# First attention of an eight-core kernel: value summaries and value fold moved in TensorE's order, filler products added

## The diff under test

TensorE computes the value summaries straight behind the key summaries, ahead of the query fold, and the value fold ahead of the first batch's scores instead of behind the second's. VectorE places the values straight behind the keys, ScalarE takes the folded values back ahead of the first exponential, and the folded values are turned one batch sooner. Sixteen filler products are added: six ahead of the wait for the averaged sums, five at the end of each of the first two batches' score steps.

```diff
--- before.py
+++ after.py
@@ -217,6 +217,7 @@
                 last.then_inc(S["turned"], 1)
                 p.keep_running(bank[VALUES], 4)
             pe.wait_ge(p.weights_loaded, 16 * len(p.weights_a))
+            p.keep_running(bank[VALUES], 6)
             quarter = lambda banks, j: bank[banks[j // 4]][:, j % 4 * P:j % 4 * P + P]
 
             def summaries(k, n):
@@ -227,12 +228,12 @@
             pe.wait_ge(S["averaged"], 1)
 
             summaries("wk", KEYS)
+            summaries("wv", VALUES)
             pe.wait_ge(S["wq_folded"], 1)
             pe.wait_ge(S["placed"], 1)
             for j in range(PAIRS):
                 last = nc.tensor.matmul(quarter(QK, j), w["wqT"][:, j, :], w["kbd"][:, j, :], start=True, stop=True)
             last.then_inc(S["qk_folded"], 1)
-            summaries("wv", VALUES)
 
             def fold_values():
                 pe.wait_ge(S["placed"], 2)
@@ -286,13 +287,14 @@
                     last = nc.tensor.matmul(bank[OUT[b % 2]][:, t * P:(t + 1) * P], tokens, vo[:, b, :], start=True, stop=True)
                 last.then_inc(S["out"], 1)
 
+            fold_values()
             for n in range(B + DEEP):
                 if n < B:
                     score(n)
                 if n == 1:
-                    fold_values()
-                if n == 2:
                     turn_values()
+                if n in (0, 1):
+                    p.keep_running(bank[SCORE[2]], 5)
                 if n >= DEEP:
                     attend(n - DEEP)
                 if DEEP - 1 <= n < B + DEEP - 1:
@@ -364,13 +366,12 @@
                     last = a(vo[:, 4 * n:4 * n + 4, :], bank[VO_TURN[n]][:, :].rearrange("p (b d) -> p b d", b=4), ACT.Copy)
                 last.then_inc(S["vo"], 1)
 
+            take_values_back()
             for n in range(B + DEEP):
                 if n < B:
                     act.wait_ge(S["shifted"], n + 1)
                     a(s[n % RING], s[n % RING], ACT.Exp, scale=HD0 ** -0.5).then_inc(S["exped"], 1)
                 if n == 1:
-                    take_values_back()
-                if n == 2:
                     take_values()
                 b = n - DEEP + 1
                 if 0 <= b < B:
@@ -470,6 +471,7 @@
                 last.then_inc(S["placed"], 1)
 
             place(0, bank[KEYS], w["bk"], kbd4)
+            place(1, bank[VALUES], w["bv"], vbd4)
             dve.wait_ge(S["qk_folded"], 1)
             v.tensor_copy(qk_by_pair[:, :, 4:8, :], by_batch(QK[1])).then_inc(S["qk"], 1)
 
@@ -500,8 +502,6 @@
             for n in range(B + DEEP):
                 if n < B:
                     shift(n)
-                if n == 0:
-                    place(1, bank[VALUES], w["bv"], vbd4)
                 if 1 <= n <= B:
                     invert(n - 1)
                 if n >= DEEP:
```

## The program it belongs to

```python
def _L0_attn_ref(x, Wq, bq, Wk, bk, Wv, bv, Wo, bo):      # x: 8 x 512 x 128, normed
    ...
    summary = ((end_sum - prev_sum) / jnp.maximum(lengths, 1.0)).astype(x.dtype)
    q = (x @ Wq + bq).reshape(b, t, HEADS, HEAD_DIM).transpose(0, 2, 1, 3)
    k = (summary @ Wk + bk).reshape(b, -1, HEADS, HEAD_DIM).transpose(0, 2, 1, 3)
    v = (summary @ Wv + bv).reshape(b, -1, HEADS, HEAD_DIM).transpose(0, 2, 1, 3)
    ...
    scores = jnp.where(allowed[None, None], scores, -jnp.inf)
    attn = jax.nn.softmax(scores, axis=-1)
    out = jnp.einsum('bhtc,bhcd->bhtd', attn, v)
    out = out.transpose(0, 2, 1, 3).reshape(b, t, inner)
    return out @ Wo + bo
```

## Baseline

| | us |
|---|---|
| time, median of 3 runs | 337.17 |
| lowest, highest | 337.14, 337.74 |
| span of the profiled execution, slowest core | 336.9 |
| spans of the eight cores in it | 330.5 to 336.9 |
| TensorE busy in the span | 268.4 (80%) |
| VectorE busy | 223.4 (66%) |
| ScalarE busy | 127.7 (38%) |

### One profiled run, no edit

How to read it: one execution, slowest core, us unless ns; L and a number is a source line. 1 busy time by engine, 2 the same in 40 slices (tenths; PEclk the granted TensorE clock), 3 DMA queues, 4 the chain that set the end, 5 groups by cost and what they waited for, 6 DMA issues and landing times. The chain is left out here.

```text
span 336.9 us, 4277 instructions; the slowest of 8 cores (330.5 to 336.9 us)
## 1 busy us (share of the span) xinstructions
PE 268.4 (80%) x1413; PEld 178.0 (53%) x1413; DVE 223.4 (66%) x616; ACT 127.7 (38%) x242; POOL 65.8 (20%) x74
## 2 busy tenths in 40 slices
PE   8876898999966667878799999675887998976840
PEld 3343798988743434545457664343554555433440
DVE  2677244799983998989878654594896562035751
ACT  1298016444521324343453223220125457714310
POOL 2100006245700570000000000057432211100200
PEclk9999678999999699999999999997897999979795
DMA  6988994000000000000000000047667000000001
GB/s 181 316 168 228 252 330 169 2 0 3 0 0 1 0 2 1 0 0 0 2 0 2 0 2 0 1 105 162 140 158 173 17 2 4 1 2 0 0 1 37
DMA packets 15547, 20.74 MB, mean 62 GB/s; under 512 B 3584, under 2 KB 9744, under 8 KB 15520
## 3 DMA queue, kind: packets, MB, share of 16 engines
q1 hardware_dynamic: 14160, 18.98, 21.2%
q10 hardware_dynamic: 1360, 1.45, 1.8%
HBM read 13.80 MB, written 0.26 MB: 42 GB/s over the span
## 5 line engine op out<-in xcount | busy, mean ns | idle before, releaser
L90 PE MATMUL bank<-ballast 128*128 128x512 bf16 x146 | 37.9, 413 | 1.4 <-POOL ballast L173 1.4
L807 PE MATMUL bank<-XT_high,own_w_high 128*128 128x512 f32 x64 | 35.3, 552 | 3.2 <-PEq L157 3.2
L869 ACT ACTIVATE own_ffn_silu<-bank 128x512 f32<-128x512 f32 x32 | 18.7, 597 | 44.7 <-PE bank L807 44.7
L1330 DVE TENSOR_REDUCE own_la_latent_peak<-bank 128x1 f32<-128x512 f32 (+3 forms) x44 | 26.8, 637 | 12.0 <-PE bank L1177 11.5
L817 PE MATMUL bank<-own_ffn_product,own_w_raw 128*128 128x512 f32 x64 | 33.8, 614 | 0.1
L1289 ACT ACTIVATE own_la_prob<-bank 128x512 f32<-128x512 f32 (+1 forms) x44 | 23.2, 559 | 16.2 <-PE bank L1199 10.5
L930 DVE TENSOR_TENSOR own_ffn_product<-own_ffn_silu,bank 128x512 f32<-128x512 f32 x32 | 21.7, 682 | 11.4 <-DVE XB L917 5.7
L1174 PE MATMUL bank<-own_la_stack 96*128 96x512 f32 (+3 forms) x64 | 21.0, 403 | 7.3 <-DMA own_la_stack<-own_la_parts 5.5
L90 PEld LDWEIGHTS bank<-ballast 128*128 128x128 bf16 x146 | 15.2, 106 | 20.0 <-issue 6.9
L807 PE MATMUL bank<-XT_high,own_w_low 128*128 128x512 f32 x64 | 25.7, 401 | 0.0
L807 PE MATMUL bank<-XT_low,own_w_high 128*128 128x512 f32 x64 | 25.5, 399 | 0.0
(11 more groups left out here) (322 smaller groups left out, 580.1 us busy)
## 6 DMA issues: line engine op xcount, KB each, us to landing
own_w_raw<-in_ffn_w SPq DMA_DIRECT2D x8, 768.0 KB, 15.9
own_la_stack<-own_la_parts SPq DMA_DIRECT2D x20, 128.0 KB, 2.6
own_la_stack<-Z SPq DMA_DIRECT2D x20, 128.0 KB, 2.4
X<-in_x SPq DMA_DIRECT2D x8, 256.0 KB, 6.8
w_wqT<-in_wqT SPq DMA_DIRECT2D x1, 512.0 KB, 7.0
w_wk<-in_wk SPq DMA_DIRECT2D x1, 512.0 KB, 5.9
w_wv<-in_wv SPq DMA_DIRECT2D x1, 512.0 KB, 7.3
w_wo<-in_wo SPq DMA_DIRECT2D x1, 512.0 KB, 7.8
```

Source lines behind the costliest of these rows:

```text
L90: self.nc.tensor.matmul(bank[:, :], self.ballast[:, 0:P], self.ballast[:, :], start=True, stop=True)
L807: last = nc.tensor.matmul(o[:, :], matrix[of_weight][:, e, c * P:(c + 1) * P], p.XT_parts[of_token][:, :], start=(i == 0), stop=(i == len( ...
L869: a(silu[n % 2][:, :], bank[n % PAIRS_UP * 2][:, :], ACT.Silu).then_inc(S["silued"], 1)
L1330: v.tensor_reduce(peak[:, heads[0]:heads[0] + n, t], bank[banks[j % len(banks)]][:, 0:n * nk].rearrange("p (h k) -> p h k", h=n), AX, ALU. ...
```

## A guess before measuring

TensorE's queue was taken to bound the path to the first scores, VectorE the batches from 67 to 93 us; -3.3 +0.35 -1.7 -1.4 -0.8 +2.6 = -4.2 us gave 333.0 us, range 331.3 to 335.8.

## On the chip

The kernel now needs 1.7% less time.

The changed kernel takes 331.7 us (median of 4 runs, 331.28 to 332.73) beside 337.46 us for the kernel before in the same comparison: 5.76 us less, a ratio of 0.9829 with a 95% interval of 0.9801 to 0.9858. In the profiled executions the slowest core went from 336.9 to 329.5 us, the median of the eight cores' spans from 332.85 to 328.55 us. A program on all eight cores sometimes runs in a slower state (356.69 us beside 337.38 for the kernel before, with granted clocks of 0.80 to 0.83 on one die), and the ratios leave such executions out.

A forecast was written before the change was run, and what follows sets the result against it.

The forecast's parts named there:

- The path runs through TensorE, and the query fold's 3.75 us fall to 2.05 with the clock up: First scores queue on TensorE behind query fold and value summaries; the fold at full clock was to give -1.7 us.
- The value summaries leave TensorE 3.3 us earlier than before: Behind the query fold, the value summaries' old place: TensorE free of them 3.3 us earlier, 40.89 to about 44.2.
- They cost 0.35 us ahead of the fold: Value summaries ahead of the query fold: 1.97 us, about 1.6 filling the wait for placed keys, so +0.35 us.
- The values come back a batch sooner and end a wait of 1.4 us: Ahead of the first turned attention: TensorE's 1.38 us wait for the values goes, entered as -1.4 us.
- Scores at a lower clock are worth 0.8 us: Scores before VectorE's fourth batch: about 0.8 us of running at a lower clock was to go, -0.8 us.
- The ten fillers between batches add 2.6 us: Filler products on TensorE between batches: +2.6 us, taken from 1.03 us for four.
- The sum, -4.2 us: All terms up to the start of VectorE's fourth batch: -3.3 +0.35 -1.7 -1.4 -0.8 +2.6 = -4.2 us.
- What VectorE's fourth batch gains, the end gets: Batches from 67 to 93 us, VectorE 90% busy and bounding: an earlier fourth batch should bring the end equally forward.
- The other side: the clock falls all the same and the end comes at 338.8 us: Clock falls at 37 us, query and value folds 3.75 us each, fillers double, end near 338.8 us; chance of slower 0.06.

## Afterwards

### Why the prediction was right, and which of its terms were off

The kernel was forecast at 333.0 us (331.3 to 335.8), 4.2 us less than before; it measured 331.7 us, 5.76 us less. The mechanism that was named held: closed waits, the clock kept up, a shorter queue on TensorE. That the sum came so close is in part luck: it was read from one core, and on that core the same terms as measured give 6.8 us, while the slowest core of the timed runs gained less.

The main cause: before the change TensorE waited 1.74 and 1.64 us ahead of the first scores and 1.38 us among the first batches. In the second of these waits or just behind it its granted clock fell to half on all eight cores, and on seven it fell again in the third or just behind it. The change cuts the first wait to 0.35 us and ends the other two, and the clock stays up on all eight. From the start of the first key summary to the start of the fourth batch's peak on VectorE a core now takes 19.38 to 19.40 us; before it took 23.27 to 26.49 us.

That the waits bring the falls is shown by opening them one at a time. With both of the first two open the clock fell on 8 of 8 cores; with only the first open (new order, six fillers left out) on 8 of 16; with only the second open (old order, six fillers added) on 6 of 8; with both closed on none of 24. With the wait for the values open it fell there on 19 of 24 cores, without it on none of 32. Each kernel was profiled in one execution, so these counts are rough.

How much is the clock and how much the order can be put together from cores that ran each version with the clock up:

| first key summary to the fourth batch's peak, clock up throughout | us |
|---|---|
| old order: 8.54 + 2.74 + 3.22 + 6.20, put together from two kernels of the old order | 20.70 |
| value summaries moved ahead, six fillers (value fold in its old place) | 19.67 |
| value fold moved ahead too | 17.23 |
| and the ten fillers between batches: the changed kernel | 19.39 |

(8.54 is from the two cores whose clock did not fall when only the six fillers were added to the kernel before; 2.74 and 3.22 are the second and third batch's peaks on the same cores; 6.20 is from the one core of the kernel before whose clock did not fall the second time.) With the clock up the order saves 3.47 us and the ten fillers take back 2.16, so 1.31 us are left. The median core gained 4.27 us (23.66 to 19.39): some 3.0 us are the clock's two falls. The three cores slowest in the stretch before gained 6.9 to 7.1 us, 5.6 to 5.8 of them by the clock. The metric is the slowest of eight cores, and one of those three was it in the profiled execution: the slowest core's span fell by 7.4 us (336.9 to 329.5), 6.93 of them in this stretch, beside 4.3 us in the median of the cores' spans. The 5.76 us between the medians of the timed runs lie between the two.

Point by point:

- **The path runs through TensorE, and the query fold's 3.75 us fall to 2.05 with the clock up.** Right: before, the first scores followed the value summaries in the queue with no wait; the fold took 3.41 to 3.75 us on the eight cores before and 2.02 on every core after.
- **The value summaries leave TensorE 3.3 us earlier than before.** Right in size for the core that was read, the slowest before (core 2): its 3.52 us were at half clock. On four other cores of the kernel before they took 1.90 us, so there the term is about 1.8 us. It also needs the value fold to fill their place: with the value fold left behind, TensorE waited 0.79 us there.
- **They cost 0.35 us ahead of the fold.** Less: from the first key summary to the fold it is 3.64 or 3.65 us after and 3.61 or 3.62 before.
- **The values come back a batch sooner and end a wait of 1.4 us.** Right: the turning of the values with the wait behind it went from 3.8 to 2.3 us of TensorE's queue, 1.5 us less. With the value fold put back in its old place the wait of 1.38 us was there again on all eight cores, and with it the second fall on four.
- **Scores at a lower clock are worth 0.8 us.** This is the step that failed, by its size. On core 2 before, beside core 0 after, the first batch's scores and gate went from 3.24 to 1.92 us, the first turned attention from 0.71 to 0.47, the fourth batch's scores up to VectorE's peak from 2.38 to 1.43: 2.51 us. The prediction rested on the clock in slices of 8.42 us, in which half clock over part of a slice looks like 0.6 or 0.8. The rows, before and then after:

```profile
44.19 0.63 PE L251 MATMUL bank<-front_mask_b,ident_b 128*128 128x512 bf16 x1
...
47.43 0.38 PE L251 MATMUL bank<-front_mask_b,ident_b 128*128 128x512 bf16 x1
...
57.68 0.63 PE L251 MATMUL bank<-front_mask_b,ident_b 128*128 128x512 bf16 x1
...
60.06 0.69 DVE L480 TENSOR_REDUCE front_peak<-bank 128x64 f32<-128x512 f32 x1 [4.92 <-PE bank L253]
```

```profile
40.43 0.38 PE L252 MATMUL bank<-front_mask_b,ident_b 128*128 128x512 bf16 x1
...
42.35 1.24 PE L90 MATMUL bank<-ballast 128*128 128x512 bf16 x5
```

- **The ten fillers between batches add 2.6 us.** 2.16: the next product starts 1.08 us after the first of five, 216 ns for one, where the prediction had divided the 1.03 us that a row shows for a group of four, 258 ns for one; a row of five shows 1.24 us, so the row's length is more than the queue is held. Leaving them out shortened the stretch by exactly that, and the clock fell on no core, so they do not earn it.
- **The sum, -4.2 us.** Too small for the core that it was worked out from: with the measured sizes the same terms give -6.8 us, and core 2's stretch went from 26.33 to 19.40 us, -6.93. That -4.2 is close to the median core's -4.27 is luck: on the median core the clock came back sooner in the kernel before than on the core that was read.
- **What VectorE's fourth batch gains, the end gets.** Right as far as the plan: from the fourth peak to the plan's first row it is 39.1 to 39.6 us before and 39.2 us after. Where the clock fell later and longer it did not hold: two cores with the value fold in its old place took 42.57 and 44.84 us. From the plan's first row to the end the cores differ for reasons that were not followed up: 234.0 to 237.8 us after, 233.7 to 237.8 before.
- **The other side: the clock falls all the same and the end comes at 338.8 us.** It fell on no core. The fall is near, though: without the six fillers it came on 2 of 8 cores, with no added filler on 6 of 8. It was priced too high, at 5.8 us above the forecast (its own terms come to 6.0, with 2.6 for ten fillers at half clock): it costs 3.2 us in the new order, the clock was back ahead of the first scores, and both of those kernels were still faster than the one before (ratios 0.9859 and 0.9826).

On the clock, stretches of 2 or 4 us read 0.50 or 1.00 in this part of the kernel except where the level changes inside them. The Trainium skill, "TensorE: Matmul & The Clock Gate", "Part 1: The HAM clock gate", says that the default state is throttled and activity releases the throttle, and lists an idle state at 1.2 GHz and a busy one at 2.4 GHz. The trace agrees on the two levels; but with the value fold in its old place one core stayed at 0.50 from 52 to 68 us with TensorE busy for 15.8 of the 16 us, so in that time activity did not release it. The same part of the Trainium skill says that the monitor's window runs freely, not started with the kernel, so that the point of change varies by about 0.5 us either way from run to run. The cores of one execution here differ by more (back at full clock by 41 us on one core, at 47 to 48 on another); the monitor itself is not seen in any trace of this case.

### What to carry to other kernels

Work that nothing needs yet is worth most where TensorE would wait for another engine: the same summaries and the same fold cost 3.47 us less in new places, and the closed waits kept the clock up, which was worth about 3.0 us on the median core. Work that is moved ahead leaves a gap where it stood, and something else has to fill it: here the value fold took the place of the value summaries. A filler product can keep the clock up where it stands in a wait that the trace shows, if the next wait is closed too: the six fillers did so in the new order (falls on none of 24 cores, 8 of 16 without them) and changed the time by nothing that can be told in the old (ratio 0.9935). It only costs where TensorE's queue has no gap, as the ten did (2.16 us). In a kernel whose time is that of its slowest core, look at the granted clock of all cores in the stretch, in windows of a few us, before a cost is read from one of them.

### What had not been expected of the hardware

Short waits made the clock fall on some cores and not on others that ran the same instructions: with the wait of 1.74 us ahead of the key summaries as the only long one, it fell on 8 of 16 cores; with the one of 1.64 us for the placed keys, and 0.35 us left of the first, on 6 of 8; with the one of 1.38 us for the values, and one of 0.79 us ahead of the first scores, on 4 of 8. How long the clock then stays low varies too: about 3 to 10 us in the kernel before, and over 16 us on one core with the value fold in its old place, where TensorE was busy for 15.8 of the 16 us from 52 to 68 at a granted 0.50.
